# Edge features of a graph network loaded two groups ahead instead of three

**Trace summary.** How to read it: one execution, slowest core, us unless ns; L and a number is a source line. 1 busy time by engine, 2 the same in 40 slices (tenths; PEclk the granted TensorE clock), 3 DMA queues, 4 the chain that set the end, 5 groups by cost and what they waited for, 6 DMA issues and landing times.

```text
span 3073.7 us, 45942 instructions
## 1 busy us (share of the span) xinstructions
PE 2368.0 (77%) x12673; PEld 1649.4 (54%) x12673; DVE 2241.8 (73%) x2950; ACT 1202.5 (39%) x2447; POOL 1798.4 (59%) x1743
## 2 busy tenths in 40 slices
PE   2113699888888888888888888888888888888833
PEld 2001466566556565655566556656566666566621
DVE  7666577777777777777777777777777777777745
ACT  2102344444444444444444444444444444444411
POOL 3463577776656666565666566656566666666221
PEclk7556799999999999999999999999999999999955
DMA  9982323444334433333444333334333444344341
GB/s 251 247 211 65 84 62 105 130 125 122 112 111 121 122 108 118 117 118 111 122 120 121 106 119 120 116 112 123 115 115 116 120 121 121 117 121 122 106 139 47
DMA packets 222707, 373.45 MB, mean 121 GB/s; under 512 B 56649, under 2 KB 112125, under 8 KB 221920
## 3 DMA queue, kind: packets, MB, share of 16 engines
q1 hardware_dynamic: 160030, 251.71, 25.8%
q0 software_dynamic: 53904, 110.47, 14.7%
q10 hardware_dynamic: 8490, 8.01, 0.8%
HBM read 287.08 MB, written 82.94 MB: 120 GB/s over the span
## 4 chain that ended last, share of the span: by engine, by line
DMA 30%; PE 17%; SPq 14%; issue 9%; ACT 6%; DVE 3%; POOL 1%; ACTq 0%; DVEq 0%; POOLq 0%
DMA nrow_d<-x_r 29%; PE bank L1178 7%; SPq L640 6%; ACT hid L915 4%; SPq L614 3%; SPq L622 2%; PE bank L1170 2%; DVE x_r L1726 2%; PE bank L1171 2%; PE bank L1172 2%; PE bank L1189 1%; SPq L608 1%; ACT x_r L962 1%; PE bank L1239 1%; PE bank L1158 1%
## 5 line engine op out<-in xcount | busy, mean ns | idle before, releaser
L784 POOL DMA_INDIRECT gathered<-qtab_d,dst_g x784 | 794.0, 1013 | 659.8 <-DVE qk L1679 452.4
L784 POOL DMA_INDIRECT gathered<-xtab_d,src_g x784 | 827.3, 1055 | 293.8 <-issue 237.2
L1656 DVE TENSOR_TENSOR xa_t<-bank,r_r 128x512 f32<-128x512 f32 x980 | 653.4, 686 | 362.6 <-PE bank L1189 329.9
L1170 PE MATMUL bank<-z_h,wt_h 128*128 128x512 f32 x1568 | 727.7, 464 | 0.0
L1172 PE MATMUL bank<-z_h,wt_l 128*128 128x512 f32 x1568 | 625.2, 399 | 0.0
L1171 PE MATMUL bank<-z_l,wt_h 128*128 128x512 f32 x1568 | 622.0, 397 | 0.0
L922 ACT ACTIVATE z_h<-xa_t 128x512 fp32r<-128x512 f32 x784 | 468.4, 636 | 301.1 <-DVE xa_t L1656 295.0
L1663 DVE TENSOR_TENSOR z_l<-xa_t,z_h 128x1024 fp32r<-128x1024 f32 x392 | 478.8, 1221 | 138.3 <-ACT z_h L922 136.6
L1178 PE MATMUL bank<-hid,w2kv 64*128 64x256 f32 x784 | 232.0, 418 | 251.4 <-ACT hid L915 247.0
L959 ACT ACTIVATE x_r<-bank 128x512 f32<-128x512 f32 x196 | 117.1, 597 | 749.4 <-DMA nrow_d<-x_r 727.6
L1189 PE MATMUL bank<-s,sel 128*128 128x512 bf16 x980 | 360.2, 402 | 14.2 <-issue 11.2
(11 more groups left out here) (236 smaller groups left out, 2965.1 us busy)
## 6 DMA issues: line engine op xcount, KB each, us to landing
nrow_d<-x_r SPq DMA_DIRECT2D x196, 288.0 KB
exb<-exd_d SPq DMA_DIRECT2D x196, 256.0 KB
dmb<-exd_d SPq DMA_DIRECT2D x196, 256.0 KB
ea_c<-in_ea_t SPq DMA_DIRECT2D x56, 448.0 KB
ea<-in_ea_t SPq DMA_DIRECT2D x196, 128.0 KB
gathered<-xtab_d,src_g POOLq DMA_INDIRECT x784
gathered<-qtab_d,dst_g POOLq DMA_INDIRECT x784
keep_c<-keep_d SPq DMA_DIRECT2D x56, 112.0 KB
```

What stands on the lines that cost most here:

```text
L784: rows_in = pool.indirect_dma_start(rows[:, c % 4, k, :], None, table, bass.IndirectOffsetOnAxis(ap=picked[:, s, at:at + 1], axis=0))
L1170: pe.matmul(ps[:, :], wt_h[rows, w, :], high, start=start, stop=False)
L1656: dve.tensor_tensor(z[:, slot, :], bank[2 + (NJ * c + i) % 2][:, :], xt[:, c % 2, :], ALU.mult).then_inc(z_ok, 1)
```

**Starting point.**

| what | value |
|---|---|
| median of 3 runs | 3099.27 us (3092.33 to 3107.16) |
| the profiled execution | 3075.49 us, its span 3073.7 us |
| PE (TensorE matmul) busy | 2368.0 us, 77% of the span |
| DVE (VectorE) busy | 2241.8 us, 73% |
| POOL (GpSimd) busy | 1798.4 us, 59% |
| ACT (ScalarE) busy | 1202.5 us, 39% |
| PE busy from 1600 to 2100 us, granted clock | 426.85 us of 500 us, 0.97 |
| DMA engines' share from 1600 to 2100 us | 0.39 |
| chain that ended last, largest shares | DMA `nrow_d<-x_r` 29%, SyncE's queue (SPq) 14%, PE 17% |

**Computes.**

```python
q = (tfn_features @ Wq).reshape(n, H, DQK)
x_dst = tfn_features[edge_dst]
wk = mlp2(edge_features, k_w1, k_b1, k_w2, k_b2)      # [E, 64] -> [E, 128]
wv = mlp2(edge_features, v_w1, v_b1, v_w2, v_b2)
k = tensor_product(x_dst, edge_sh, wk, Cqk).reshape(-1, H, DQK)
v = tensor_product(x_dst, edge_sh, wv, Cv).reshape(-1, H, DV)
attn = jnp.einsum('ehd,ehd->eh', q[edge_src], k)
amax = jax.ops.segment_max(attn, edge_src, num_segments=n)
ex = jnp.exp(attn - amax[edge_src])
denom = jax.ops.segment_sum(ex, edge_src, num_segments=n)
alpha = ex / (denom[edge_src] + 1e-16)
upd = jax.ops.segment_sum(v * alpha[..., None], edge_src, num_segments=n)
# tensor_product: sum over s < 9 of sh[:, s] * (x_e @ C[:, s, :]), times w
```

**Modification.** The function that loaded both the edge features and the harmonics of a group is cut in two. The harmonics are still loaded for the group three ahead. The features are loaded for the group two ahead, ahead of them in the same step; their wait, `past(sp, wv_ps, j, c, 2)`, is for the weights product of the group two before the one loaded, as it was. No other line differs.

```diff
             def load_edge(j, c):
                 past(sp, wv_ps, j, c, 2)
                 hold()
                 sp.dma_start(ea2[:, c % 2, :],
                              edges_t[:, bass.ds(group(j, c) * G, G)].rearrange("d (f w) -> f d w", f=2)
                              ).then_inc(ea_in[c % 2], 16)
+
+            def load_harmonics(j, c):
                 past(sp, shb_ps, j, c, 4, NJ)
                 hold()
                 if not isinstance(j, int) or c >= 2:
...
             def body(j, c):
+                if live(j, c + 2):
+                    load_edge(j, c + 2)
                 if live(j, c + 3):
-                    load_edge(j, c + 3)
+                    load_harmonics(j, c + 3)
                 s = batch_at(c, 5)
                 if live_batch(j, s):
                     load_rs(j, s)
```

**Effect.** Run time went down by 9.0%.

The changed kernel takes 2816.98 us, the median of 4 runs (2815.75 to 2823.25), against 3096.64 us (4 runs, 3092.33 to 3107.16) for the kernel before. The ratio is 0.9098, with a 95% interval of 0.9077 to 0.9119: 9.0% faster. The profiled execution took 2817.71 us, its span 2815.9 us.

What follows compares the result with a forecast made beforehand. The prediction took a closed loop through the sync engine's queue, not the edge features, to bound the kernel. It summed 3099 - 247 (TensorE's wait for hid) + 30 (wait left) = 2882 us and predicted 2880 us, range 2825 to 2960 us.

Steps and rivals of the forecast that it cites:

- a loop through the sync engine's queue: Sync queue, row store, ScalarE's rows and relu, weights product: claimed to bound the kernel; waits 727.6 us ScalarE, 247.0 us TensorE.
- the feature load arrives no later: Sync engine's queue: the feature load still goes out after the same weights product as before.
- the scan of sums becomes the queue's next gate: Sync engine's queue: after the change its other transfers wait for the scan, 1621.14 plus 1.22 us.
- the row store then lands in time: Row buffer: 2 us of issues and 6 us of store from 1622.4; ScalarE's 727.6 us go off the path.
- the buffer free some 5 us before ScalarE wants it: Row buffer: forecast free at about 1630.5 us, while ScalarE wants it a turn later, near 1635.
- what is left of TensorE's wait for the relu: TensorE before its weights product: about 0.15 us a group stays, 30 us over 196 groups, of 247.0 us.
- the sum 3099 - 247 + 30: Whole kernel: time before, less TensorE's wait for hid, plus the wait left over, giving 2882 us.
- the turn of the queue that the prediction reads: Sync engine's queue around 1615.82 to 1625.17 us: row store starts at 1622.19, takes 5.34 us; TensorE waits 2.88 us.
- the lower end of the range: Whole kernel: 2825 us, the fastest time in the forecast range up to 2960 us.
- The way in which the kernel was said to end slower: Sync queue held by scan and exponents sends features late: 0.3 us more TensorE wait a group, 3160 us; slower, chance 0.02.

**Why the prediction was right in its mechanism and its direction, and wrong in its size.**

The main cause. In the kernel before, the row store of each group stood in the sync engine's in-order queue behind a wait for the weights product of a much later group. ScalarE waited for that store before it could go on to the relu, and the relu is what the next weights product needs. That closed a loop that had to be gone round once in every step and took 13.3 us in the mean. The changed kernel, in which TensorE is busy 94% of the stretch from 1600 to 2100 us, takes 11.8 us a step in the mean and 11.6 us in most steps. The change lets the store leave one weights product earlier, so that one turn of the loop has two steps to run in: ScalarE now writes a row buffer 10.6 us after the store from it has gone out, against 6.4 us before, and in the steady part it never waits for the store to land. TensorE's idle time before its weights product fell from 251.4 to 20.7 us, and the time from 3096.64 to 2816.98 us. That the loop is the cause was shown from three sides. With four row buffers and nothing changed in the queue the kernel took 2828.27 us. With the old wait put back into the changed kernel it took 3119.89 us (these runs stood beside 3102.75 us for the kernel before). With the store only moved ahead of the harmonics and exponents in the old queue, 2.6 us earlier behind the same wait, it took 2811.39 us.

- Right: that a loop through the sync engine's queue bounds the kernel, not the features. In the changed kernel the chain of work that ended last holds 1% of DMA instead of 30%.
- Right: that the feature load arrives no later, because its wait was left as it was. In the steady part of the changed trace no weights step waits for features. Even when they went out one group later, with the old wait back, the kernel took only 0.5% more than before.
- Right: that the scan of sums becomes the queue's next gate, and that the row store then lands in time. Of 727.6 us that ScalarE waited for row stores 34.2 us remained, all of it after 2669 us, when the pipeline runs empty. I had the buffer free some 5 us before ScalarE wants it; issued 10.6 us ahead, with a landing of 6.3 us in the kernel before, it is about that.
- About right: what is left of TensorE's wait for the relu. I allowed 30 us; 20.7 us of idle time stand before the weights product. All of TensorE's idle time together fell from 705.7 us (3073.7 less 2368.0 busy) to 486.0 us (2815.9 less 2329.9), by 219.7 us. The sum had 247 - 30 = 217 us.
- Wrong, and the step that failed: the sum 3099 - 247 + 30 had only idle time in it, and put the change of TensorE's busy time at nothing. That time fell by 38.1 us, from 2368.0 to 2329.9 us, for the same 12,673 matmuls, because the granted clock fell less often. It was 0.97 from 1600 to 2100 us and became 0.99. In the kernel before, TensorE waited 1.3 us in the mean and up to 3.1 us for each relu, and its clock kept falling from 2.4 to its lower level of 1.2 GHz for moments. From 400 to 2660 us, ahead of the long stretch at the lower level at the very end, that trace has 27 such drops, 113 us in all, and the trace of the changed kernel 4, 20 us in all. Each of the 27 began within 4 us of the start of an idle stretch of TensorE of 1.8 to 3.2 us. Half of the 92 us between them is 46 us, an estimate of what the lower level cost at most, and 38.1 us were measured. The experiments side with it (their traces hold 12,478 matmul records each, so they compare only with each other; drops are again counted from 400 to 2660 us). With the old wait put back there are 38 drops, 143 us, and TensorE is busy 2346.2 us. With four row buffers there are 7, 27 us, and it is busy 2304.5 us; with the store moved up 3, 14 us, and 2300.9 us. The Trainium skill, on the page TensorE: Matmul & The Clock Gate, section What's actually happening, says that a throttled clock is the default and activity releases it; these rows agree.

One of the 27 drops in the kernel before: TensorE idle for 2.81 us, behind it a matmul that takes 0.63 us where it takes 0.38 us at the upper level, and the stretches before and at it (timeline; then us, PE, PEld, DVE, ACT and POOL busy, granted clock, DMA share, GB/s).

```profile
906.79 0.50 PE L1178 MATMUL bank<-hid,w2kv 64*128 64x256 f32 x1 [2.81 <-ACT hid L915]
...
907.51 0.63 PE L1178 MATMUL bank<-hid,w2kv 64*128 64x256 f32 x1
```

```profile
890.00:900.00 10.00, 9.90 (x57) 6.77 (x55) 7.96 (x12) 5.76 (x12) 7.61 (x8) 1.00 0.39 100
903.00:912.00 9.00, 6.19 (x34) 4.27 (x30) 4.75 (x11) 4.83 (x11) 6.65 (x8) 0.81 0.24 65
```

- Also mis-sized: I took terms read in one profiled execution of 3075.49 us off a median of 3099.27 us. None of the 17 measured runs of the kernel before was as fast as the profiled one (3090.82 us the fastest), so the trace may well have shown less waiting than a median run had. The two profiled spans differ by 219.7 + 38.1 = 257.8 us, the medians by 279.7 us, which leaves 21.9 us that no term of the sum held. The granted clock was 0.909 in the profiled execution and 0.897 to 0.907 in the 13 runs beside the experiments, so part of it may be the same thing; no run separates it.
- Not in the working, and harmless: the turn of the queue that the prediction reads also holds two loads of flags, 1.89 us, between the harmonics and the exponents. It is one of the longer turns. In most the store goes out 3.5 us behind the feature load instead of 6.1, and TensorE's mean wait for the relu is 1.3 us and not 2.88. The sum took the totals over the kernel and not this turn.
- The time, 2817 us, lies 8 us below the lower end of the range, 2825 us. That end allowed for less of a relu wait, but for no shorter busy time.

The way in which the kernel was said to end slower, features sent late by a queue that stands at the scan and at exponents, did not come about: nowhere in the changed kernel's layer 1 does TensorE wait for features.

The Trainium skill, on the page DMA: Bandwidth & Descriptors, section Anatomy of one DMA — SWDGE (gpsimd) path, says that DMA engines do not wait on semaphores and that any such wait is made by the issuing sequencer before it dispatches. The section is about transfers that GpSimd issues; the trace of the sync engine's queue agrees: in the kernel before the sync engine issues nothing from 1607.1 us, when its row store is out, to 1616.07 us, the first issue behind the weights product.

**What to carry to other kernels.**

An in-order DMA queue joins things that have nothing to do with each other: a wait written for one load delays all stores behind it, and a store's landing can hold an engine that the first wait depends on. When the chain of waits goes round such a loop, compare its length with the step that the busiest engine would take by itself. It can be taken off the path by a wait on an older event, by more buffers (four instead of two) or by moving the store up in the queue, and all three gave about the same here, 2811 to 2828 us. And anything inside the loop, a transfer that slows the store too, counts in full. When idle time on TensorE is to go, look at the granted clock as well: its busy time may shrink with it, here by 38.1 us beside 219.7 us of idle time. And take the terms of a sum off the execution that they were read in: the profiled one was 21 us faster than the median.

**What the runs showed of the hardware that I had not expected.**

The changed kernel is so even that what is left stands out. Four times in its trace TensorE, VectorE and ScalarE stand still together for nothing that the profile shows. These are the pieces of "issue" over 3 us in the chain of the changed kernel up to 2600 us (start us, us, what):

```profile
1006.82 4.11 issue
...
1340.18 4.11 issue
...
1674.27 3.28 issue
2008.08 3.50 issue
```

They lie 333.4, 334.1 and 333.8 us apart, which is 28 groups, the length of one turn of the hardware loop. The kernel before has them too: four of 2.7 to 3.2 us, 373 to 375 us apart, which is 28 of its longer steps. The work around the second gap of the changed kernel (timeline; [idle before, releaser]):

```profile
1340.68 0.69 DVE L1674 TENSOR_TENSOR h_all<-bank,wk 128x512 f32<-128x512 f32 x1 [2.67 <-issue]
...
1342.62 0.69 ACT L931 ACTIVATE wk<-bank,b2k 128x512 f32<-128x512 f32 x1 [3.62 <-issue]
...
1344.30 1.03 PE L1193 MATMUL bank<-s,sel 128*128 128x512 bf16 x2 [4.11 <-issue]
```

And the stretches before, at and after it (us, then PE, PEld, DVE, ACT and POOL busy, granted clock, DMA share, GB/s):

```profile
1300.00:1340.00 40.00, 38.01 (x215) 26.66 (x214) 32.28 (x44) 19.15 (x39) 26.89 (x28) 1.00 0.44 134
1340.00:1345.00 5.00, 0.89 (x4) 0.31 (x3) 1.29 (x2) 1.26 (x2) 3.78 (x5) 0.70 0.39 122
1345.00:1352.50 7.50, 7.50 (x30) 5.82 (x29) 5.12 (x7) 2.86 (x5) 1.07 (x2) 0.75 0.14 41
1352.50:1359.50 7.00, 6.42 (x43) 4.58 (x42) 5.59 (x9) 3.00 (x8) 4.03 (x4) 1.00 0.43 142
```

TensorE does nothing for 4.11 us, and the granted clock, 1.00 before, averages 0.70 and 0.75 over the 5 us with the gap and the 7.5 us behind it: two bf16 matmuls that took 0.60 us in the steps before take 1.03. The four gaps are also the only places of the changed kernel's steady part in which the clock dropped. The Trainium skill, on the page Runtime: NRT & Kernel Launch, section Instruction fetch mechanics, says that instructions are fetched ahead in sequence only, and that a taken branch to a target outside the fetched pages stops the engine for a fetch. The gaps at each turn of the loop agree with that, and so does the DMA traffic: from 1340 to 1345 us the queues that bring instructions moved 6 packets, and in the whole 40 us before them 8. No run here took the loop away, so that the engines stand for the fetch is likely, but not shown.

It was also new that a feature load of 128 KB lengthens a store of 288 KB, issued 3.5 us later in most turns, by 0.8 us (6.33 us in the mean, and 5.53 us with the load cut to a thirty-second), while the DMA engines were busy only 0.39 of the time from 1600 to 2100 us.
